# One dense group per step in all four stages of a two-layer graph network, with the scatter split by partition

**Profiler page.** The page is one execution under the profiler, slowest core; times in us unless marked ns, Lnnn a source line. Parts: engine busy times, 40 slices in busy tenths (PEclk is TensorE's granted clock), DMA queues, the critical chain, the costliest instruction groups (busy, mean ns, idle before and its releaser), DMA issues.

```text
span 1625.3 us, 27203 instructions
## 1 busy us (share of the span) xinstructions
PE 1285.9 (79%) x7351; PEld 998.0 (61%) x7351; DVE 1047.5 (64%) x4068; ACT 818.7 (50%) x3390; POOL 771.3 (47%) x806
## 2 busy tenths in 40 slices
PE   3999999999999999997767767677665386777763
PEld 3888888888777877776655555555553243444431
DVE  5555555555677777776556666676665775666663
ACT  1666666666656666664425454454545132333332
POOL 5444444444445555553044544545442055656565
PEclk9999999999999999998878878989887697889796
DMA  2666666666555555554334434444341043333331
GB/s 81 195 193 193 194 194 194 191 195 190 177 165 193 171 189 184 174 191 150 113 110 132 134 123 132 134 136 138 122 126 55 26 129 103 123 106 118 108 114 56
DMA packets 140004, 233.81 MB, mean 144 GB/s; under 512 B 26276, under 2 KB 42709, under 8 KB 139852
## 3 DMA queue, kind: packets, MB, share of 16 engines
q1 hardware_dynamic: 114668, 193.13, 35.9%
q0 software_dynamic: 25184, 38.94, 8.9%
HBM read 129.06 MB, written 115.59 MB: 151 GB/s over the span
## 4 chain that ended last, share of the span: by engine, by line
PE 39%; DVE 20%; issue 14%; another core or an unknown queue 12%; ACT 6%; DMA 5%; SPq 1%; POOL 1%; DVEq 0%; POOLq 0%; ACTq 0%
PE bank L611 13%; PE bank L608 4%; PE bank L596 4%; PE bank L617 3%; PE bank L638 3%; DVE delta L1256 3%; PE bank L637 3%; DVE delta L1245 3%; DMA x_in<-node_rows 2%; DVE out_st L1147 2%; ACT squares L859 2%; DVE y_e L1264 2%; PE bank L810 2%; DVE node L1275 2%
## 5 line engine op out<-in xcount | busy, mean ns | idle before, releaser
L611 PE MATMUL bank<-w_yz,x_t 128*128 128x256 f32 x1568 | 440.1, 406 | 0.0
L859 ACT ACTIVATE squares<-bank 128x256 bf16<-128x256 f32 (+1 forms) x784 | 292.7, 379 | 220.0 <-remote 126.4
L611 PEld LDWEIGHTS bank<-w_yz,x_t 128*128 128x128 f32 x1568 | 321.9, 205 | 65.5 <-issue 5.5
L524 POOL DMA_INDIRECT ring<-y_rows,src_i x196 | 196.6, 1003 | 261.6 <-DVE src_i L1209 147.7
L483 POOL DMA_INDIRECT ring<-in_x,src_i x196 | 185.9, 948 | 207.6 <-PE bank L617 153.8
L548 POOL DMA_INDIRECT out<-out_st,dst_inner x196 | 197.0, 1005 | 166.2 <-ACT out_st L982 97.6
L483 POOL DMA_INDIRECT ring<-in_x,heads_all x196 | 186.1, 950 | 187.4 <-PE bank L617 142.3
L608 PE MATMUL bank<-bias_yz,ones_b 128*128 128x512 bf16 x392 | 159.3, 406 | 71.8 <-DVE out_st L1147 56.1
L1142 DVE RECIPROCAL s_z<-root_z 128x2 f32<-128x2 f32 x392 | 63.4, 162 | 195.1 <-ACT root_z L874 129.8
L1147 DVE TENSOR_TENSOR out_st<-bank,s_z 128x256 f32<-128x256 f32 x392 | 166.4, 424 | 13.6 <-DVE s_z L1142 0.2
L859 ACT ACTIVATION_READ_ACCUMULATOR squares<-bank 128x1 f32 (+1 forms) x784 | 156.1, 199 | 0.0
(11 more groups left out here) (284 smaller groups left out, 2581.1 us busy)
## 6 DMA issues: line engine op xcount, KB each, us to landing
x_in<-in_x SPq DMA_DIRECT2D x195, 256.0 KB
out<-out_st SPq DMA_DIRECT2D x195, 256.0 KB
src_rows<-delta SPq DMA_DIRECT2D x49, 256.0 KB
y_rows<-y_e SPq DMA_DIRECT2D x49, 256.0 KB
node_rows<-node SPq DMA_DIRECT2D x49, 256.0 KB
ring<-src_rows SPq DMA_DIRECT2D x49, 256.0 KB
x_in<-node_rows SPq DMA_DIRECT2D x49, 256.0 KB
src_rows<-rows SPq DMA_DIRECT2D x49, 256.0 KB
```

Of the source, the lines that this page charges most:

```text
L524: pool.indirect_dma_start(tile_of(ring, k, j), None, y_rows.rearrange("p (t d) -> (p t) d", d=D), bass.IndirectOffsetOnAxis(ap=q_i[:, t:t ...
L611: mm = pe.matmul(bank[0:parts, b, j * 256:j * 256 + 256], x_t[:, k % 2, r:r + parts], w_yz[:, :], start=False, stop=True, skip_group_check ...
L859: return nc.scalar.activation(squares_to, in_, ACT.Square, scale=float(D) ** -0.5, accum_out=out1)
```

**Starting point.**

| | before |
|---|---|
| time, median of 3 runs (lowest to highest) | 1627.73 us (1620.64 to 1631.01) |
| profiled execution: its time, its span | 1627.04 us, 1625.3 us |
| busy over the span: TensorE, VectorE, ScalarE, GpSimd | 1285.9, 1047.5, 818.7, 771.3 us |
| 160 to 260 us, first stage: busy TensorE, VectorE, ScalarE, GpSimd; granted clock | 99.01, 59.32, 66.09, 45.29 of 100 us; 1.00 |
| 560 to 660 us, second stage, the same | 93.56, 76.13, 65.14, 53.19 of 100 us; 1.00 |
| 960 to 1060 us, third stage, the same | 68.96, 62.59, 47.89, 46.93 of 100 us; 0.88 |
| 1460 to 1520 us, last stage, the same | 44.52, 38.60, 20.71, 38.20 of 60 us; 0.86 |

**Computes.**

```python
def layer0(x, edge_index, W_msg, b_msg, W_upd, b_upd):
    src, dst = edge_index
    messages = concatenate([x[src], x[dst]], -1) @ W_msg + b_msg
    agg = segment_sum(messages, dst, N)
    return concatenate([x, agg], -1) @ W_upd + b_upd

def layer1(x, edge_index, W, att_src, att_dst):      # 4 heads of 32
    # self loops are appended to the edges
    h = (x @ W.T).reshape(n, H, HD)
    alpha = leaky_relu(sum(h * att_src, -1)[src] + sum(h * att_dst, -1)[dst], 0.2)
    e = exp(alpha - segment_max(alpha, dst)[dst])
    e = e / segment_sum(e, dst)[dst]
    return segment_sum(h[src] * (e[:, :, None] + 1.0), dst, n)

x = layernorm(x + layer0(x, edge_index, ...))
x = layernorm(x + layer1(x, edge_index, ...))
```

**Patch.** All four stages get one dense group per step, so the first stage hands 49 groups to the last. 40 of the 98 lookups move to the first stage, one per step; the second has none; the third keeps 58, two per step in its first 29 steps. In the first stage the product and the sums that the scan reads have one pair of PSUM banks in place of two. The second stage multiplies each node row by all 136 columns (128 of `h` and 8 attention terms, before 8), ScalarE copies `h` out and it is stored; the last stage loads it, and its transposes and its own product go. The last stage's result is written in place over the edge rows, after their sums have been stored. Partitions 0 to 107 are scattered step by step, after one wait for as many dense stores as the last destination of partition 107 asks for. Partitions 108 to 127 (20 of them) are saved to memory instead, loaded again as 112 partitions of 35 rows after the last dense store, and scattered in 35 further scatters.

```diff
...
     FULL = N // GROUP
     TAIL = (N - FULL * GROUP) // J
     NG = FULL + 1
-    A_PER, B_PER, C_PER = 2, 1, 1
-    B0 = A_PER * NV
-    C0 = B0 + B_PER * NV
-    assert D == P and T == NV * ST and N == FULL * GROUP + TAIL * J and NG == C0 + C_PER * NV
+    B0, C0, D0 = NV, 2 * NV, 3 * NV
+    assert D == P and T == NV * ST and N == FULL * GROUP + TAIL * J and NG == 4 * NV
     assert T * P - E < T and NV % 4 == 1
     NU = T // 2
-    AHEAD = 8
-    B_LOOK = NV - AHEAD
+    A_LOOK, A_NU = 8, 40
+    EARLY = P - LATE
+    LP = 112
+    LT = LATE * T // LP
+    LS = -(-LT // 4)
+    assert LT * LP == LATE * T and LS <= 9
     EDGES_LAST = E - (P - 1) * T
-    HA = D + H
+    HA, HB = D + H, D + 2 * H
     SENT = N
     x_main = x[0:FULL * GROUP, :].rearrange("(n p j) d -> n p (j d)", p=P, j=J)
...
+            def load_d(v):
+                atleast(sp, total_made, v - 3)
+                sp.dma_start(ring[:, v % 4, :], step_cols(node_rows, v)).then_inc(node_loaded[v % 4], 16)
+                atleast(sp, parts_made, v - 3)
+                sp.dma_start(h_buf(v), step_cols(h_rows, v)).then_inc(h_loaded[v % 4], 16)
+            def store_sums(v):
+                sp.wait_ge(summed, v * ST + ST)
+                sp.dma_start(step_cols(src_rows, v), rows[:, v * ST:(v + 1) * ST, :].rearrange("p a d -> p (a d)")
+                             ).then_inc(sums_stored[v % 2], 16)
+            def store_late(v):
+                sp.wait_ge(fin_made, v + 1)
+                sp.dma_start(step_cols(late_rows, v), rows[EARLY:P, v * ST:(v + 1) * ST, :].rearrange("p a d -> p (a d)")
+                             ).then_inc(late_saved, 16)
+            for v in range(3):
+                load_d(v)
+            def step_d(v, i, s, g, first):
+                if v > 0:
+                    store_sums(v - 1)
+                dense(g)
+                if v + 3 < NV:
+                    load_d(v + 3)
+                if v >= 3:
+                    store_late(v - 3)
+            over_steps(D0, step_d)
+            store_sums(NV - 1)
+            store_out(LAST_GROUP)
+            for v in range(NV - 3, NV):
+                store_late(v)
+            sp.wait_ge(late_saved, 16 * NV)
             sp.wait_ge(xt_made, NG)
...
+            for k in range(4):
+                sp.wait_ge(out_stored[k], 16 * (NG // 4))
+            late_tiles = late_rows.rearrange("q (t d) -> (q t) d", d=D).rearrange("(p i) d -> p (i d)", i=LT)
+            for k in range(LS):
+                w = min(4, LT - 4 * k) * D
+                sp.dma_start(late_buf(k)[0:LP, 0:w], late_tiles[:, 4 * k * D:4 * k * D + w]).then_inc(late_loaded, 16)
...
+            for dest, table, landed in ((first_x1, node_rows, first_x1_landed), (first_h, h_rows, first_h_landed)):
+                pool.indirect_dma_start(dest, None, table.rearrange("p (t d) -> (p t) d", d=D),
+                                        bass.IndirectOffsetOnAxis(ap=first_at[:, :], axis=0)).then_inc(landed, 16)
+            pool.wait_ge(due_made, 1)
+            stores_due = pool.value_load(groups_due[EARLY - 1:EARLY, 0:1], min_val=16, max_val=16 * (NG // 4))
+            for k in range(4):
+                pool.wait_ge(out_stored[k], stores_due)
+            pool.tensor_tensor(due_f[:, :], ident[:, 0:1], ident[:, 0:1], ALU.subtract)
             for v in range(NV):
-                k = v % 4
                 if v == NV - 1:
                     pool.wait_ge(sums_stored[0], 16 * (NV // 2 + 1))
...
                                             ).then_inc(first_sum_landed, 16)
                 pool.wait_ge(fin_made, v + 1)
                 for j in range(ST):
...
+                    t = v * ST + j
+                    pool.indirect_dma_start(out[:, :], bass.IndirectOffsetOnAxis(ap=dst_inner[0:EARLY, t:t + 1], axis=0),
+                                            rows[0:EARLY, t, :], None, bounds_check=N - 1, oob_is_err=False
+                                            ).then_inc(out_scattered, 16)
+            for k in range(4):
+                pool.wait_ge(out_stored[k], 16 * (NG // 4))
+            pool.wait_ge(late_idx_loaded, 16)
+            for k in range(LS):
+                pool.wait_ge(late_loaded, 16 * LS)
+                for i in range(4 * k, min(4 * k + 4, LT)):
+                    pool.indirect_dma_start(out[:, :], bass.IndirectOffsetOnAxis(ap=late_i[0:LP, i:i + 1], axis=0),
+                                            late_buf(k)[0:LP, (i % 4) * D:(i % 4 + 1) * D], None, bounds_check=N - 1,
+                                            oob_is_err=False).then_inc(late_scattered, 16)
...
                 pe.wait_ge(at_ready, v + 1)
-                atleast(pe, ysrc_made, v - 1)
-                atleast(pe, scanned, v * ST - ST)
-                b = 4 + 2 * (s % 2)
+                atleast(pe, ysrc_made, v)
+                atleast(pe, scanned, v * ST)
+                b = 4
                 pe.matmul(bank[:, b, :], ones_b[:, :], bias_y[:, :], start=True, stop=True)
                 pe.matmul(bank[:, b + 1, :], ones_b[:, :], bias_c[:, :], start=True, stop=True)
                 for j in range(ST):
...
+            def look_up(u):
+                pe.wait_ge(ge_made, u + 1)
+                atleast(pe, found, u - 1)
...
+                for a in range(2):
+                    c = a * (T + 4)
+                    pe.matmul(bank[:, look_bank(u), c:c + T + 1], ge[:, u % 2, a * P:(a + 1) * P], look[:, 0, :],
+                              start=True, stop=False)
+                    mm = pe.matmul(bank[:, look_bank(u), c:c + T + 1], ge[:, u % 2, a * P:(a + 1) * P], look[:, 1, :],
+                                   start=False, stop=True)
+                mm.then_inc(look_made, 1)
+            def step_a(v, i, s, g, first):
+                transpose_x(g)
+                if prior(g) is not None:
+                    make_yz(prior(g))
                 a2(v, s)
-                transpose_x(g1)
-                make_yz(d1)
+                look_setup(v)
+                if 0 <= v - A_LOOK < A_NU:
+                    look_up(v - A_LOOK)
...
-                    mm = pe.matmul(bank[:, 4, 2 * H * j:2 * H * (j + 1)], x1_t[:, j * P:(j + 1) * P], w_a[:, :],
-                                   start=True, stop=True)
+                    mm = pe.matmul(bank[:, 4 + j // 2, (j % 2) * HB:(j % 2 + 1) * HB], x1_t[:, j * P:(j + 1) * P],
+                                   w_ha[:, :], start=True, stop=True)
...
+                if A_NU + 2 * v < NU:
+                    look_up(A_NU + 2 * v)
+                make_yz(prior(g))
+                if A_NU + 2 * v + 1 < NU:
+                    look_up(A_NU + 2 * v + 1)
...
-            def d_transpose(v, i, s):
-                pe.wait_ge(node_loaded[s % 4], 16 * (i + 1 if s < 4 else i + 2))
-                atleast(pe, d_t_ready, v - 1)
-                transpose4(s % 2, x_in[:, s % 4, :]).then_inc(d_t_made, 1)
-            def d_h(v, s):
-                pe.wait_ge(d_t_ready, v + 1)
-                atleast(pe, parts_made, v - 1)
-                for j in range(ST):
-                    c = slice(j * P, (j + 1) * P)
-                    mm = pe.matmul(bank[:, 2 + s % 2, c], e_t[:, s % 2, c], w_h[:, :], start=True, stop=True)
-                mm.then_inc(d_h_made, 1)
             def total_x1(v, s):
+                pe.wait_ge(node_loaded[s], 16 * (v // 4 + 1))
                 atleast(pe, fin_made, v - 3)
-                pe.matmul(bank[:, 4 + s % 4, :], ident[:, :], x_in[:, s % 4, :], start=True, stop=False)
+                pe.matmul(bank[:, 4 + s, :], ident[:, :], ring[:, s, :], start=True, stop=False)
             def total_terms(v, s):
                 pe.wait_ge(parts_made, v + 1)
-                b = 4 + s % 4
-                pe.matmul(bank[:, b, :], ident[:, :], self_term[:, s % 2, :], start=False, stop=False)
+                pe.matmul(bank[:, 4 + s, :], ident[:, :], self_term[:, v % 2, :], start=False, stop=False)
                 pe.wait_ge(summed, v * ST + ST)
-                pe.matmul(bank[:, b, :], ident[:, :], rows[:, bass.ds(v * ST, ST), :].rearrange("p a d -> p (a d)"),
+                pe.matmul(bank[:, 4 + s, :], ident[:, :], rows[:, v * ST:(v + 1) * ST, :].rearrange("p a d -> p (a d)"),
                           start=False, stop=True).then_inc(total_made, 1)
-            def step_d(v, i, s, gs, first):
-                if not is_end(v):
-                    d_transpose(v + 1, i, s + 1)
+            def step_d(v, i, s, g, first):
+                transpose_x(g)
+                make_yz(prior(g))
+                if first:
+                    pe.wait_ge(soft_dve, SOFT_W)
                 total_x1(v, s)
-                if not is_end(v):
-                    d_h(v + 1, s + 1)
                 total_terms(v, s)
-            pe.wait_ge(soft_dve, SOFT_W)
-            d_transpose(0, 0, 0)
-            d_h(0, 0)
-            over_steps(pe, 0, 0, step_d)
+            over_steps(D0, step_d)
```

(203 more changed lines are left out.)

253 lines of the change are left out of this document (98 added, 155 removed).

**Estimate beforehand.** No stage was taken as balanced: TensorE 99% busy in the first, no engine over 80% in the last. Terms: 1627.7 - 105 - 5 - 25 + 60 + 15 = about 1567 us, range 1520 to 1612.

**Outcome.** The edit saved 7.9% of the run time.

| | before | after |
|---|---|---|
| time, median of 10 runs (lowest to highest) | 1624.18 us (1613.81 to 1631.01) | 1495.15 us (1486.76 to 1503.33) |
| ratio to before, 95% interval | | 0.9207 (0.9173 to 0.9242) |
| span of the profiled execution | 1625.3 us | 1493.6 us |

What follows compares the result with a forecast made beforehand.

Steps and rivals of the forecast that it cites:

- First stage: First stage: one dense group fewer per step relieves TensorE; 6.0 us a step expected, about 105 us saved.
- Second stage: Second stage: 136-column product adds 39 us, last eight steps return from 10 to about 8 us; net 5 us saved.
- Third stage: Third stage: 16 steps fewer carry lookups and become some 1.5 us shorter; 25 us saved.
- Last stage: Last stage: transposes and product leave TensorE, a dense group comes; 7.4 us a step, 60 us added.
- The way to the slower side: Last stage: lower TensorE clock and in-order waits give 9 us steps; second stage 20 us longer; about 1640 us; slower 0.09.
- The wait counted from the data: Last stage: the wait counted from destinations should not bind, since 107 partitions end near row 71,000; no size given.
- The end: Tail: 35 late scatters at 1.0 us each, a save and load ahead, present scatter backlog gone; 15 us added.
- The backlog of scatters that was to vanish: Tail: the present scatter backlog vanishes, counted within the 15 us added; no size of its own.

**Why the forecast had the sign right and the size wrong.**

The main cause of the 129 us saved is two moves of about equal worth. With the dense groups of the last stage put back into the first and nothing else undone, the kernel took 1569.8 us against 1495.2, so the dense move is worth 74.7 us. With 8 lookups ahead of the third stage in place of 40, it took 1568.9 us, so the lead is worth 73.7 us. With both undone it took 1638.7 us against 1622.7 before, so the rest of the change costs 15.9 us in sum: the stored product, the result in place, the split scatter, one pair of result banks in the first stage, and the eight lookups that left the second stage. Their shares were not tried one by one. The forecast was 60 us saved, to 1567 us, with a range from 1520 to 1612; step by step:

- **First stage, right.** The step was to fall from 8.2 to 6.0 us and save 105 us; it saved 103.6. TensorE had been 99% busy with two dense groups per step. The moved lookups were to cost 0.5 us of each step and cost none: 292.5 us with 40 of them there, 293.6 with 8.
- **Second stage, one term mis-sized.** The forecast added 0.8 us of TensorE a step for 128 more columns, 39 us in all, and let the last eight steps, slowed by lookups, fall from 10 to about 8 us each, 16 us in all. These two terms give 23 us added; the 5 us saved that it wrote would need most of the 39 us to fall into the 7% of the time in which TensorE was idle, which it did not say. The groups show 14.8 us per 14 steps for 8 columns and 16.7 for 136: 0.14 us a step, 7 us in all. The product had already taken about as long as its weight loads, 13.4 us. The first 40 steps took 297.3 us in place of 292.9, the last eight 59.8 in place of 86.3. The stage got 23.1 us shorter, not 5. The Trainium skill ("TensorE: Matmul & The Clock Gate", section "Back-to-back issue gap") says that the spacing of matmuls in a stream is set by the weight load and the matmul together; the trace agrees: in these groups the matmuls start 112 ns apart with 8 columns and 116 ns apart with 136.
- **Third stage, the failed step.** The forecast said that 16 steps fewer carry lookups and become 1.5 us shorter each, a size for which it named no row. Steps with two lookups became the shorter ones: 6.2 us against 8.3 before, and 6.9 in steps without, which are uneven (why was not tried). Before, GpSimd stood idle for 83 of 200 us until VectorE had named the next rows, eight tiles at a time, so that every second step took 10.4 to 11.6 us and the others about 6.1. With 40 lookups done ahead the wait is gone; with 8 it is back at 81 of 200 us and the stage takes 433.4 us against 362.9. With 20 ahead, and so ten steps more with lookups, the kernel took 1494.6 us, the same. The row that shows this wait stands in the trace of the kernel before, and the forecast has no term for it. The stage got 64 us shorter where 25 were forecast.
- **Last stage, right in sign, the term furthest off in size.** With one dense group per step, the forecast was 7.4 us a step and 60 us added; it is 6.7 us and 16.6 added. VectorE was put at about 6 us a step and is busy for 5.1 (151.94 us for 30 steps). The trace before had this number: 122.08 of 200 us at 6.4 us a step are 3.9 us, and the 1.2 us priced for the new work make 5.1. Most steps take 5.75 us, and TensorE is busy for 5.56 us of such a one (from 1195.58 us). Without the dense groups the stage takes 287.7 us, with them 321.8: 0.7 us a step for work that had taken 111 us in the first stage. The rest of the change to this stage, from which the transposes and the product went, paid half of it: 305.2 us before, 287.7 without dense groups. The way to the slower side, a lower clock in this stage and 9 us a step, was put at 1640 us; its terms make about 1670 (1.6 us more in each of 49 steps and a second stage 25 us above its forecast, on top of 1567). The clock went the other way: the granted clock is 0.79 without the dense groups, 0.85 before and 0.97 with them. The Trainium skill ("TensorE: Matmul & The Clock Gate", Part 1) says that the default state is throttled and that activity releases the throttle. The trace agrees: the same 512-column product takes 632 ns beside the dense groups and 757 ns without them.
- **The wait counted from the data, right.** Before its first scatter GpSimd waits for as many dense stores as the last destination of partition 107 asks for. This was not to bind, and the first scatter is issued at 1108.4 us, just as the first step's results, begun at 1106.9 us, are done.
- **The end, mis-sized the other way.** 15 us were to be added, 42.8 were. The 35 late scatters were priced at the 1.0 us that one is busy, but they start 1.25 us apart and take 44 us in a row. The rest stood in the same row of the trace before: besides 173.9 us busy, 57.3 us idle for 173 scatters with no wait that the profile shows, 0.33 us each. Ahead of the late scatters the save and load take the time from the last result (1431.1 us) to the first late scatter (1443.0 us). The backlog of scatters that was to vanish was smaller than this: all that followed the last self term took 32.8 us before.

The errors in the second, third and last stage, 18, 39 and 43 us too cautious, outweigh the 28 us too few at the end.

What stays open: in the last stage most steps are 5.7 to 5.9 us apart, with longer ones between them. With the dense groups put back into the first stage, more than half of this stage's steps are about 4.1 us apart, and the long ones reach 12.4, so the dense group costs the short steps 1.6 us each and takes much of that from the pauses. Why the pauses come was not tried. The chain of the kernel after shows gaps of some 4 us that it puts down to an unknown queue:

```profile
1202.12 4.23 another core or an unknown queue
...
1222.32 4.25 another core or an unknown queue
```

ScalarE waits there for the transposed dense group. In the first of them TensorE's records of the transposes end near 1201.9 us and ScalarE's copy starts at 1206.37; what holds it between was not found.

**What to carry to other kernels.**

When a gather takes its row numbers from work of the same loop, read what ends the gather engine's idle time: if it is the engine that makes the numbers, more lead is worth more than fewer lookups. Four steps of lead were too few here, 10 enough, and 20 no better. Look for a stage with idle time on every engine when work can be moved: the dense groups cost 34 us there, against 111 in a stage that one engine filled. Price a row of transfers by the distance between their starts, not by the busy time of one, and look whether a product with few columns is already as long as its weight loads before you price more columns.

**What was not expected of the hardware.**

- A float32 product of 128x128 weights took 259 ns per matmul with 8 columns and 292 ns with 136, with weight loads of about 190 ns in both: 17 times the columns for 13% more time. From start to start it was 112 and 116 ns.
- More work made TensorE's own work shorter: 632 ns for a 512-column matmul at a granted clock of 0.97 to 0.98, 757 ns at 0.79 with less work around it.
- A scatter of 112 rows keeps GpSimd for 0.94 us and the next one starts 1.25 us after its start, so each costs 0.3 us that no busy time shows.
